# A decoder block on one core: self-attention's order of work changed, and the inverse roots of its Q/K norms moved to VectorE

### Which function is being tuned?

```python
def _L0_attn_ref(hidden_states, Wqkv, q_ln_w, q_ln_b, k_ln_w, k_ln_b, Wout):
    qkv = jnp.einsum('bsd,ed->bse', hidden_states, Wqkv)
    qkv = jnp.clip(qkv, -CLIP_QKV, CLIP_QKV)
    q, k, v = jnp.split(qkv, [D_MODEL, 2 * D_MODEL], axis=-1)
    q = _layer_norm(q, q_ln_w, q_ln_b)
    k = _layer_norm(k, k_ln_w, k_ln_b)
    ...
    scores = jnp.einsum('bqhd,bkhd->bhqk', q, k) * scale
    scores = scores + slopes[None, :, None, None] * rel[None, None]
    scores = jnp.where(causal[None, None], scores, jnp.float32(-1e+30))
    probs = jax.nn.softmax(scores, axis=-1)
    out = jnp.einsum('bhqk,bkhd->bqhd', probs, v).reshape(B, S, D_MODEL)
    return jnp.einsum('bsd,ed->bse', out, Wout)
...
x = _layernorm(x + _L0_attn_ref(x, ...), axis=-1)
x = _layernorm(x + _L0_xattn_ref(x, ctx_4096, ctx_4096, ...), axis=-1)
x = _layernorm(x + _L0_ffn_ref(x, ...), axis=-1)
```

### Which lines change?

TensorE turns Q of tile i+1 ahead of the output projection of tile i-1, not behind it. V of a tile is projected, clipped and split one step later (step i does V of tile i+1 and Q, K of tile i+2), so step 6 has a V projection, and the first K and V projections of cross-attention move from step 7 into step 6. At the start Q and K of tiles 0 and 1 are projected before V of tile 0, into separate PSUM banks. The scores wait for the gathered output of the step before by halves. The inverse roots of Q and K are finished on VectorE with the function `rsqrt`, and the normalisation itself moves from VectorE to ScalarE for tiles 2 to 7. On VectorE the last low parts of the probabilities stand ahead of both gathers; in the last steps the row statistics are taken in one piece in step 6 and their inverse roots in step 7. Buffers are laid out anew for this, and the loads and splits of cross-attention's first weights and context are issued earlier.

```diff
         xt_raw = top["v_cols"][:].rearrange("p (c t) -> p c t", c=C)
-        xt = split("xt", [P, 2, C, P])
+
+        wkv = top["wkv"]
+        xt = [[w[:, 1, :].rearrange("p (c t) -> p c t", c=C), a[:], w[:, 0, :].rearrange("p (c t) -> p c t", c=C)]
+              for a, w in zip(split("xt", [P, C, P]), wkv)]
...
@@ -125,16 +129,17 @@
         R = [ps("aR0"), ps("aR1")]
         T = [ps("aT0"), ps("aT1")]
         SC = ps("aS", (P, 4, D))
-        BANKS = R + [SC[:, 0, :], SC[:, 1, :]]
+        FIRST = [(R[0][:, :], R[1][:, :], SC[:, 2, :]), (SC[:, 0, :], SC[:, 1, :], R[0][:, :])]
+        BANKS = [R[0], R[1], SC[:, 0, :], SC[:, 1, :], R[0], T[1]]
...
-                wait(pe, att_out, 2 * i)
                 for c in range(C):
+                    if c % 2 == 0:
+                        wait(pe, att_out, 2 * i - 1 + c // 2 if i else 0)
...
             def step(i):
                 one, two = i + 1 < NT, i + 2 < NT
@@ -342,46 +357,67 @@
                 if one:
                     turn_k(i + 1)
                 if two:
-                    project(i + 2, 0)
-                elif not one:
-                    project_kv(0)
+                    have_x(i + 2)
+                    if i == 0:
+                        pe.wait_ge(qk_clipped, 1)
+                    else:
+                        pe.wait_ge(v_clipped, i + 1)
+                    project(i + 2, 0, R[0][:, :])
+                elif one:
+                    pe.wait_ge(v_clipped, NT - 1)
+                    project(NT - 1, 2, R[0][:, :])
+                if one:
+                    turn_q(i + 1)
                 if i > 0:
                     project_out(i - 1)
-                if one:
-                    turn_q(i + 1)
                 turn_probs(i, 0, one)
                 turn_probs(i, 1, one)
                 if two:
-                    project(i + 2, 1)
-                elif not one:
-                    project_kv(1)
+                    pe.wait_ge(*((y_added, i) if i else (qk_clipped, 2)))
+                    project(i + 2, 1, R[1][:, :])
+                elif one:
+                    pe.wait_ge(y_added, NT - 2)
+                    wait_later(pe, WK[0])
+                    project_kv(0)
                 weigh(i, 0)
                 turn_probs(i, 2, one)
                 weigh(i, 1)
                 turn_probs(i, 3, one)
                 if two:
-                    project(i + 2, 2, range(0, 2))
-                elif not one:
-                    pe.wait_ge(top["k_lo"], 1)
+                    pe.wait_ge(qk_clipped, 2 * i + 5)
+                    project(i + 1, 2, R[0][:, :], range(0, 2))
+                elif one:
+                    pe.wait_ge(v_clipped, NT)
+                    wait_later(pe, WV[0])
+                    project_kv(1, range(0, 2))
+                else:
                     pe.wait_ge(top["vt_out"], 1)
+                    pe.wait_ge(y_added, NT - 1)
                     nt.turn(pe, EARLY[0:2], BANKS)
                 weigh(i, 2)
                 weigh(i, 3)
                 if two:
-                    project(i + 2, 2, range(2, C))
+                    project(i + 1, 2, R[0][:, :], range(2, C))
+                elif one:
+                    project_kv(1, range(2, C))
...
             pe.wait_ge(ident_in, 1)
-            for j in range(3):
-                project(0, j)
+            for n in range(2):
+                have_x(n)
+                for j in range(2):
+                    project(n, j, FIRST[n][j])
             turn_k(0)
             turn_q(0)
-            for j in range(3):
-                project(1, j)
+            project(0, 2, FIRST[0][2])
...
+            def norm(n):
+                act.wait_ge(inverted, n - 1)
+                for j in range(2):
+                    last = nc.scalar.activation(qk_tok[:, j, :], qk_tok[:, j, :], ACT.Identity,
+                                                bias=shift_qk[:, j:j + 1], scale=rstd[:, j:j + 1])
+                last.then_inc(qk_normed, 1)
...
             def step(i):
-                one = i + 1 < NT
+                one, two = i + 1 < NT, i + 2 < NT
+                split_v(i)
                 if i > 0:
...
                 if one:
                     affine(i + 1, 0)
+                    spread_q(i + 1)
                 else:
-                    act.wait_ge(top["k_done"], 1)
-                    act.wait_ge(kblk_lo, NT)
-                    nc.scalar.activation(top["k"][0][:], R[0][:, :], ACT.Copy).then_inc(top["k_hi"], 1)
-                exps(i, 1)
+                    act.wait_ge(top["v_done"], 1)
+                    nc.scalar.activation(top["v_cols"][:], R[0][:, :], ACT.Copy).then_inc(top["vt_out"], 1)
                 probs_hi(i, 0)
                 probs_hi(i, 1)
+                exps(i, 1)
...
+
+            def aggregate(n, chain):
+                chain.link(stats(n, 1))
+                wait(dve, qk_normed, n)
                 nc.vector.memset(tmp2[:], 0.0)
                 for j in range(2):
                     last = nc.vector.bn_aggr(mv[:, j, :], st6[:, j, :])
                 chain.link(last)
 
             def norm(n):
...
             def step(i):
                 one, two = i + 1 < NT, i + 2 < NT
                 mask(i, 0)
@@ -609,39 +676,43 @@
                 mask(i, 1)
                 row_max_of(i, 1)
                 if two:
-                    clip_q(i + 2)
+                    clip_qk(i + 2, 0)
+                    stats(i + 2, 0)
+                elif one:
+                    later(BY_DVE)
+                    clip_v(NT - 1)
+                else:
+                    nt.invert(dve, EARLY)
+                    nt.shift(EARLY)
+                sums(i, 0)
                 if i > 0:
                     add_out(i - 1)
-                sums(i, 0)
-                if not one:
-                    dve.wait_ge(top["k_hi"], 1)
-                    nc.vector.tensor_tensor(top["k"][1][:], R[0][:, :], top["k"][0][:].bitcast(F32),
-                                            ALU.subtract).then_inc(top["k_lo"], 1)
                 probs_lo(i, 0)
                 probs_lo(i, 1)
                 sums(i, 1)
                 invert(i)
                 if two:
-                    clip_k(i + 2)
+                    clip_qk(i + 2, 1)
                     chain = Chain(dve, step_n, STEPS_N * i)
-                    stats(i + 2, chain)
-                    rsqrt_start(nc, chain, mv[:, :, 1], rstd[:]).then_inc(guessed, 1)
+                    aggregate(i + 2, chain)
+                    rsqrt(nc, chain, mv[:, :, 1], rstd[:], tmp2[:])
+                    nc.vector.scalar_tensor_tensor(shift_qk[:], mv[:, :, 0], -1.0, rstd[:], ALU.mult,
+                                                   ALU.mult).then_inc(inverted, 1)
                 elif one:
-                    nt.stats(dve, EARLY[0:3])
+                    dve.wait_ge(y_added, NT - 2)
+                    nt.stats(dve, EARLY)
                 probs_lo(i, 2)
+                probs_lo(i, 3)
                 gather(i, 0)
-                probs_lo(i, 3)
+                gather(i, 1)
                 if two:
-                    norm(i + 2)
+                    clip_v(i + 1)
                 elif one:
-                    nt.stats(dve, EARLY[3:])
-                    nt.invert(dve, EARLY)
-                    nt.shift(EARLY)
+                    dve.wait_ge(top["k_hi"], 1)
+                    nc.vector.tensor_tensor(top["k"][1][:], R[1][:, :], top["k"][0][:].bitcast(F32),
+                                            ALU.subtract).then_inc(top["k_lo"], 1)
                 else:
                     nt.split_lo(dve, EARLY[0:2], BANKS)
-                gather(i, 1)
-                if two:
-                    clip_v(i + 2)
...
-            weights_lo((0, 2, 4, 6))
+            def first(n, chain):
+                aggregate(n, chain)
+                rsqrt(nc, chain, mv[:, :, 1], rstd[:], tmp2[:])
+                norm(n)
...
-            def invert(n):
-                pool.wait_ge(guessed, n - 1)
-                var, y, t = mv[:, :, 1], rstd[:], tmp2[:]
-                chain = Chain(pool, newton, 12 * (n - 2))
-                chain.link(nc.gpsimd.tensor_tensor(var, var, halves[:, 0, :], ALU.mult))
-                for k in range(3):
-                    chain.link(nc.gpsimd.tensor_tensor(t, y, y, ALU.mult))
-                    chain.link(nc.gpsimd.tensor_tensor(t, t, var, ALU.mult))
-                    chain.link(nc.gpsimd.tensor_tensor(t, t, halves[:, 1, :], ALU.add))
-                    last = nc.gpsimd.tensor_tensor(y, t, y, ALU.mult)
-                    if k < 2:
-                        chain.link(last)
-                last.then_inc(inverted, 1)
...
             def step(i):
                 one, two = i + 1 < NT, i + 2 < NT
-                if i > 0:
-                    split_v(i)
+                if one and not two:
+                    later(WK)
+                    later(CTX0[0:1])
                 shift(i, 0)
+                split_v(i)
...
                     spread_q(i + 1)
```

(212 more changed lines are left out.)

50 lines of the change are left out of this document (30 added, 20 removed).

### What did one profiled run look like?

How to read it: one execution, slowest core, us unless ns; L and a number is a source line. 1 busy time by engine, 2 the same in 40 slices (tenths; PEclk the granted TensorE clock), 3 DMA queues, 4 the chain that set the end, 5 groups by cost and what they waited for, 6 DMA issues and landing times. The chain is left out here.

```text
span 1015.5 us, 14431 instructions
## 1 busy us (share of the span) xinstructions
PE 944.1 (93%) x5184; PEld 768.5 (76%) x5184; DVE 544.6 (54%) x926; ACT 420.0 (41%) x776; POOL 363.8 (36%) x325
## 2 busy tenths in 40 slices
PE   5898989866999999999999999999999799999994
PEld 3777777665788888888888888888888668888883
DVE  7677777875443444344343434443444656555556
ACT  4644444535353343334523542434343314333323
POOL 6666666654051340341233213402421312222312
PEclk9899999968999999999999999999999799999998
DMA  8311110020121110120121101101102040111002
GB/s 307 129 33 32 33 32 22 22 81 3 54 78 27 42 43 21 41 62 0 41 62 33 50 21 41 52 10 41 52 0 83 1 168 25 59 42 41 0 0 83
DMA packets 25545, 49.93 MB, mean 49 GB/s; under 512 B 3488, under 2 KB 3488, under 8 KB 25120
## 3 DMA queue, kind: packets, MB, share of 16 engines
q1 hardware_dynamic: 25504, 49.39, 16.1%
HBM read 43.09 MB, written 2.10 MB: 44 GB/s over the span
## 5 line engine op out<-in xcount | busy, mean ns | idle before, releaser
L1226 DVE TENSOR_TENSOR q_lo<-cR,q_hi 128x512 fp32r<-128x512 f32 x64 | 44.3, 692 | 134.0 <-ACT q_hi L1133 134.0
L1350 POOL TENSOR_TENSOR c_probs<-c_probs,c_mx 128x1024 f32<-128x1024 f32 x16 | 30.4, 1903 | 218.2 <-DVE c_mx L1265 218.2
L59 PE MATMUL cR<-wd_hi,c_ot_lo 128*128 128x512 f32 x256 | 102.1, 399 | 0.0
L59 PE MATMUL eF<-big_hi,x_cols_lo 128*128 128x512 f32 x256 | 99.9, 390 | 1.1 <-PEq L881 1.1
L61 PE MATMUL cR<-wd_hi,c_ot_hi 128*128 128x512 f32 x256 | 100.5, 393 | 0.0
L60 PE MATMUL cR<-wd_lo,c_ot_hi 128*128 128x512 f32 x256 | 100.4, 392 | 0.0
L59 PE MATMUL cR<-x_cols_hi,big_lo 128*128 128x512 f32 x256 | 100.1, 391 | 0.0
L61 PE MATMUL cR<-x_cols_hi,big_hi 128*128 128x512 f32 x256 | 100.0, 391 | 0.0
L61 PE MATMUL eF<-big_hi,x_cols_hi 128*128 128x512 f32 x256 | 99.6, 389 | 0.0
L60 PE MATMUL eF<-big_lo,x_cols_hi 128*128 128x512 f32 x256 | 99.6, 389 | 0.0
L60 PE MATMUL cR<-x_cols_lo,big_hi 128*128 128x512 f32 x256 | 99.6, 389 | 0.0
(11 more groups left out here) (211 smaller groups left out, 2330.4 us busy)
## 6 DMA issues: line engine op xcount, KB each, us to landing
raw<-in_w_q SPq DMA_DIRECT2D x32, 256.0 KB, 2.9
raw<-in_w_d SPq DMA_DIRECT2D x32, 256.0 KB, 2.9
raw<-in_w_e SPq DMA_DIRECT2D x8, 1024.0 KB, 5.4
raw<-in_w_kv SPq DMA_DIRECT2D x16, 256.0 KB, 2.9
x_cols_hi<-x_cols_hi SPq DMA_DIRECT2D x32, 128.0 KB, 2.3
raw<-in_w_qkv SPq DMA_DIRECT2D x12, 256.0 KB, 4.6
v_cols<-in_x_cols SPq DMA_DIRECT2D x8, 256.0 KB, 2.9
x_tok<-in_x_rows SPq DMA_DIRECT2D x1, 2048.0 KB, 12.5
```

The source lines that it names most:

```text
L59: nc.tensor.matmul(out, ll, rh, start=start, stop=False)
L1226: return nc.vector.tensor_tensor(dst, src, hi.bitcast(F32), ALU.subtract).then_inc(done, 1)
L1350: nc.gpsimd.tensor_tensor(v2, v2, mx[:].unsqueeze(2).broadcast_to([P, 4 * TH, S]), ALU.subtract).then_inc(shifted, 1)
```

### How fast was the old version?

| | |
|---|---|
| time, median of 3 runs | 1020.44 us (1019.03 to 1024.77) |
| profiled execution: its time, its span | 1017.33 us, 1015.5 us |
| PE busy over the span | 944.1 us (93%) |
| VectorE, ScalarE, GpSimd busy | 544.6, 420.0, 363.8 us |
| mean granted TensorE clock | 0.967 of full speed |

### What was expected?

TensorE was taken to bound the kernel, busy 944.1 of 1015.5 us, with gains only in the first nine slices: 4 us at the start, 9 in the steps, 6 at the end, sum 19, giving 1002 us, range 988 to 1016.

### Did it help?

Faster: a run takes 1.0% less time than it did.

The changed kernel takes 1010.86 us (median of 5 runs, 1005.59 to 1012.79) against 1019.03 us before (median of 5 runs, two more than in the table above): a ratio of 0.990, with a 95% interval of 0.985 to 0.994. The profiled execution took 1007.04 us, its span is 1005.1 us; it ran at a mean granted clock of 0.967, the run that gave the median at 0.963. These are the slices of its page, in which self-attention takes the first ten; the granted clock still falls at the start and in the last two slices of self-attention.

The account below looks back on a forecast made before the run.

Parts of the forecast that it names:

- 9 us for the steps: In the steps: turn_probs' 8.3 us wait for Q columns mostly goes, plus about half the gather wait; together 9 us.
- half of the gather's wait left: In ordinary steps: of the 4.8 us that scores wait for the gather, about half should go.
- the move of the roots costs little: In the steps: ten small VectorE operations, about 1.7 us a step, covered by PE's weighing, turns and half a V projection.
- four projections ahead of the first turn win 4 us at the start: At the start: four projections in separate banks fill about 4 of 7.0 us of PE waits.
- the waits that the forecast named: At the start: PE waits 4.0 us for normalised rows and 3.0 us for a free bank.
- strongest way to a slower time: In six steps: roots meet GpSimd's spreading of K, small VectorE operations take 1.19 us; about 1025 us; chance of slower 0.08.
- the end gains 6 us: At the end: step 6's 8.0 us gather wait goes, step 7 loses two projections; 6 us, higher clock included.

### Why the time fell by about half of what was forecast

The main cause of the gain is that Q is turned ahead of the output projection. With that alone undone the kernel took 1021.48 us, a ratio of 0.999 to the kernel before, and its six steps 153.3 us, as before (153.4). It does not do it alone: put into the kernel before without the rest, it gave a ratio of 0.993, since part of the freed time became a longer wait for the gather. In the whole change that wait is gone; which of its other parts removes it, no run separates. The forecast had this mechanism, and named 9 us for the steps, with half of the gather's wait left; they lost 15.9 us in the profiled execution.

The forecast was 1002 us with a range of 988 to 1016 us, and the time of 1010.86 us lies in it, but by luck: the steps gained 7 us more than their term, while start and end, forecast to gain 4 and 6 us, lost 2.3 and 2.9. Besides the size for the steps, three of its steps failed.

That the move of the roots costs little, as PE's weighing, turns and half a V projection cover it, was wrong. With the roots of Q and K back on GpSimd, and the normalisation back on VectorE, the kernel took 1002.23 us: a ratio of 0.980 (0.974 to 0.986) to the kernel before, against 0.990 (0.985 to 0.994) for the whole change. VectorE is not busier for the move: in a step of the changed kernel it works 19.8 us, with the roots on GpSimd 20.1 us. What the traces show is a matter of order: the roots, 2.3 us of chain, now stand in VectorE's fixed order between K's clip and the last low parts and gathers. VectorE in one step of the changed kernel, then in the same step with the roots on GpSimd:

```profile
121.72 0.16 DVE L74 TENSOR_TENSOR tmp<-rstd 128x2 f32<-128x2 f32 x1
...
123.48 0.16 DVE L699 SCALAR_TENSOR_TENSOR shift_qk<-mv,rstd 128x2 f32<-128x2 f32 x1
123.56 1.28 DVE L637 TENSOR_TENSOR pt_lo<-aT,pt_hi 128x512 fp32r<-128x512 f32 x2
```

```profile
120.21 0.17 DVE L67 TENSOR_SCALAR rstd<-mv 128x2 int32<-128x2 int32 x1
120.28 0.68 DVE L629 TENSOR_TENSOR pt_lo<-aT,pt_hi 128x512 fp32r<-128x512 f32 x1
```

Behind the roots PE waits 0.4 us a step for a low part, 2.2 us in five steps; most of the 8.6 us between the medians is not this wait. In the profiled executions the six steps differ by 4.5 us (137.5 and 133.0), with a mean granted clock of 0.96 against 0.99. Where one of the two last low parts or both were taken ahead of the roots, the time stayed (1010.68 and 1010.94 us): the wait moved to the next consumer, the fourth low part or the scaled output. On GpSimd the same roots ran beside the low parts and the first gather. Why the scaled output is late with the roots behind both low parts is read, not tested: GpSimd scales behind its share of splitting a later x into high and low parts, which follows ScalarE's normalisation, which waits for the roots. So the normalisation on ScalarE may be part of the cost: normalisation on VectorE with the roots there too was not tried, and the share of each is not shown.

That four projections ahead of the first turn win 4 us at the start failed, though not in the waits that the forecast named: those fell from 7.0 to 1.5 us, and the four projections ran without a break once their weights were there. What it put at nothing is a wait behind them. PE was through with its projections at 26.5 us, one projection fewer than before, and then waited 10.7 us, so that the first scores started 2.3 us later. V of tile 0 now lies in a bank that the scores write, and VectorE clipped it behind tile 1's roots and two weight subtractions; the roots met GpSimd's spreading of K. VectorE's timeline of the changed kernel, with GpSimd's in the second view:

```profile
27.29 1.73 DVE L74 TENSOR_TENSOR tmp<-rstd 128x2 f32<-128x2 f32 x1
29.05 1.82 DVE L75 SCALAR_TENSOR_TENSOR tmp<-tmp,mv 128x2 f32<-128x2 f32 x1
...
33.49 0.16 DVE L76 SCALAR_TENSOR_TENSOR rstd<-tmp,rstd 128x2 f32<-128x2 f32 x1
...
36.39 0.69 DVE L580 TENSOR_SCALAR v_tok<-aS 128x512 f32<-128x512 f32 x1
```

```profile
27.10 3.75 POOL L770 TENSOR_TENSOR x_cols_lo<-k_lo,heads 128x1024 fp32r<-128x1024 f32 x2
```

Operations of 0.16 us took up to 1.8 us while GpSimd ran. The Trainium skill (GPSIMD Engine Reference, section Key points) says that GpSimd shares its SBUF interfaces with VectorE and contends with VectorE instructions that have two SBUF inputs or run in a two-port mode; the trace agrees, with 1.73 and 1.82 us against 0.16. Small operations stretched in this way are what the forecast had named as its strongest way to a slower time, but they came at the start; in the steps from 70 to 150 us the same operations took 0.16 us. Reordering VectorE won little: with V clipped early and the last weight subtractions early too, the first scores started 3.8 us sooner, the second only 1.5, and PE still waited 6.9 us, for Q's low part on GpSimd.

That the end gains 6 us failed: it became 2.9 us longer, about as much as the one projection more that it now holds. The 8.0 us wait of the gather is gone, but others took its place. In step 6 K's projection for cross-attention, put there to fill time, itself waited 3.6 us for a bank. In the last step VectorE now does the inverse roots of the row statistics (4.1 us, from 210.2 to 214.3 us) ahead of the low parts that PE waits 4.9 us for:

```profile
210.39 1.87 DVE L67 TENSOR_SCALAR ln_rstd<-ln_mv 128x6 int32<-128x6 int32 x1
...
215.90 1.28 DVE L637 TENSOR_TENSOR pt_lo<-aT,pt_hi 128x512 fp32r<-128x512 f32 x2
```

Of this wait and of the one in step 6 the causes are read, not tested. Then GpSimd ran five subtractions for cross-attention's context and weights (6.2 us) ahead of scaling the attention output. With only the scaling put first, cross-attention started at 240.2 us instead of 243.9 in the profiled executions, and the kernel took 1005.44 us (ratio 0.985, 0.979 to 0.992).

### What carries over to other kernels?

Where every engine has a fixed order, ask of each moved chain not only how much work it is but which consumer stands behind it: here the move of 2.3 us of tiny operations a step, with the normalisation, cost about 8 us over the kernel, by short waits and a lower granted clock that a busy total does not show. A gap that a neighbour fills (here Q's turn with the output projection) can be worth more than its own wait, as what stands behind it also comes on time: with the turn late again, a second wait of 0.9 us a step, for a bank, came with the one of 1.3 us for Q's columns. When a wait only moves after an edit, look first at the chain ahead of both consumers.

### What did the hardware show?

The granted clock fell to its half level, 1.2 instead of 2.4 GHz, for part of a step in which PE had waited only 0.4 us. With V of tile 0 clipped early, five steps in a row look like this:

```profile
108.34:132.26 23.92, 23.48 (x191) 0.93 0.14 34
```

The same order of instructions took 22.4 us at a clock of 1.00 in other steps, so a fall costs 1.5 us here. With the roots on GpSimd, where PE did not wait at all in four of the five steps behind the first, all five ran at 1.00. With the roots behind both low parts PE waited 1.6 us a step, and the five steps ran at 1.00 too. So a wait did not always bring a fall; what decides it stays open. The five runs of the changed kernel, 1005.59 to 1012.79 us, go with their mean granted clock, 0.968 to 0.960.
